# A recommendation tower: the Gram in eighths among lookups and layer 1, layer 2 turned, the last layer on VectorE, eight looked-up tables in the first block

## What was changed

- Tile layout: the Gram of a tile has one PSUM tensor, is made in eight parts, and is transposed by VectorE out of PSUM directly; `gram_sb` and its two copies are gone.
- In the loop, the Gram of the previous block's tile b stands in parts among the first lookups, and that of tile a among the matmuls of layer 1.
- The dense features arrive transposed from the host's layout and need no transposition on TensorE.
- Layer 2 makes samples x outputs: 4 matmuls of 256 columns per tile in place of 8 of 128. Bias, maximum and the product with `W_top3` are two VectorE instructions (`last_layer`).
- The first block looks up 8 tables and gathers the other two, so it gathers 18 rows per sample. The Gram and layer 2 of its last tile move into the loop, as everywhere; `end()` holds what is left behind the loop.

The core of the diff follows; removed lines stand in the functions above and are left out, as are the renumbered semaphores.

```diff
+    QUADS = [list(range(x, min(x + QUAD, F))) for x in range(NM, F, QUAD)] + [list(range(NM0, NM))]
+    FILLS = len(QUADS) - 1
+    EXTRA = FILLS
+    assert FILLS == 4
...
+    pair_order = [(0, q) for q in range(PAIRS0)]
+    MADE = (2, 0, 1, 3, 4)
     for s in range(1, S):
+        pair_order += [(s, q) for q in MADE]
...
+                    sp.wait_ge(mx_filled, mx_at["h1b", t - T] + 1)
+                sp.dma_start(dT[:, t % T, :], dense_columns[t]).then_inc(dense_in[t % T], 16)
...
             sp.dma_start(ids_sb[:, 0, :], ids_t[:, 0, :]).then_inc(ids_first_in, 16)
+            load_ids(0, 0)
...
             load_table(1)
...
+            for j in range(RAW, NM0 + 1):
                 load_table(j)
...
+                if j == 3:
+                    load_ids(0, 2)
+                if j == 5:
+                    load_ids(0, 3)
+                if j == 7:
+                    load_ids(1, 2)
+            raw_slot_free(sp, 7)
             sp.dma_start(w1s, W_top1[0:D, :]).then_inc(w1s_in, 16)
             sp.dma_start(w1, W_top1[D:D + Z, :].rearrange("(k p) n -> p k n", p=ZK)).then_inc(w1_in, 16)
...
+            load_table(9)
             load_ids(1, 0)
+            load_ids(1, 1)
+            raw_slot_free(sp, 9)
+            sp.dma_start(w2, W_top2.rearrange("(k p) n -> p k n", p=P)).then_inc(w2_in, 16)
+            load_ids(1, 3)
+            load_ids(1, 4)
+            load_dense(2)
...
+            def wait_lookup(s, q, first):
+                if first:
+                    if q >= 2:
+                        pe.wait_ge(looked_copied, q - 1)
+                    pe.wait_ge(onehot_ok, VC * q + VC)
+                else:
+                    if q != 1:
+                        pe.wait_ge(looked_copied, PAIRS * s - 1 + max(q - 1, 0))
+                    pe.wait_ge(onehot_ok, VC * PAIRS * s + VC * MADE.index(q))
...
+                for c in chunks:
+                    pe.matmul(lk[q % 2][:, h, :], table_hi[:, j, c, :], onehot[q % 3][:, c, BS * h:BS * h + BS],
+                              start=(c == 0), stop=False)
+                    last_mm = pe.matmul(lk[q % 2][:, h, :], table_lo[:, j, c, :], onehot[q % 3][:, c, BS * h:BS * h + BS],
+                                        start=False, stop=(c == VC - 1))
+                if h == 1 and chunks[-1] == VC - 1:
+                    last_mm.then_inc(looked_up, 1)
...
+            def gram(i, g):
+                for at in range(GT // 8 * g, GT // 8 * g + GT // 8):
+                    for c in range(GS):
+                        items = eT[:, P * i + GT * c + at, 0:ITEMS]
+                        last_mm = pe.matmul(gm[SLOT * c:SLOT * c + ITEMS, at, 0:ITEMS], items, items,
+                                            start=True, stop=True)
+                if g == 7:
+                    last_mm.then_inc(gram_done, 1)
...
+            def layer1_dense(i, m, parity):
+                pe.matmul(mx[parity][:, m % 2, :], w1s[:, P * m:P * m + P], dT[:, i, :], start=True, stop=False)
...
+            def layer1(m, ks, parity):
+                for k in ks:
+                    last_mm = pe.matmul(mx[parity][:, m % 2, :], w1[:, k, P * m:P * m + P], featsT[:, k, :],
+                                        start=False, stop=(k == ZC - 1))
+                if m % 2 == 1 and ks[-1] == ZC - 1:
+                    last_mm.then_inc(mx_filled, 1)
+            def layer2(k, parity):
+                last_mm = pe.matmul(mx[parity][:, 0:M2, :].rearrange("p m b -> p (m b)"), h1T[:, k, :], w2[:, k, :],
+                                    start=(k == 0), stop=(k == M1 - 1))
+                if k == M1 - 1:
+                    last_mm.then_inc(mx_filled, 1)
...
+            def first_block():
+                for j in range(NM0):
+                    if j % 2 == 0:
+                        wait_lookup(0, j // 2, True)
                     pe.wait_ge(hi_ok, j + 1)
                     pe.wait_ge(lo_ok, j + 1)
...
+                    if j in (3, 4, 5, 6, 7):
+                        first_turn(0, fills_of(0)[j - 3])
                 pe.wait_ge(gm_zero, 2)
+                pe.wait_ge(looked_copied, PAIRS0)
+                pe.wait_ge(turned_copied, len(fills_of(0)))
+                pe.wait_ge(dense_copied, 1)
+                for g in range(8):
+                    gram(0, g)
+                first_turn(1, EXTRA)
+                first_turn(1, 0)
+                turn_feats(0, 1, 0)
+                first_turn(1, 1)
                 pe.wait_ge(w1s_ok, 1)
                 pe.wait_ge(w1_in, 16)
+                pe.wait_ge(mx_copied, 1)
+                layer1_dense(0, 0, 1)
+                layer1(0, range(ZC), 1)
+                layer1_dense(0, 1, 1)
+                layer1(1, range(ZC), 1)
+                first_turn(1, 2)
+                layer1_dense(0, 2, 0)
+                layer1(2, range(ZC), 0)
+                layer1_dense(0, 3, 0)
+                layer1(3, range(ZC), 0)
+                first_turn(1, 3)
+                pe.wait_ge(w2_in, 16)
 
             def later_block(s):
+                pe.wait_ge(turned_copied, T * FILLS * s + T)
+                pe.wait_ge(dense_copied, T * s)
+                pe.wait_ge(gram_turned, T * s - 1)
+                for j in range(4):
+                    gram(1, 2 * j)
+                    if j % 2 == 0:
+                        wait_lookup(s, j // 2, False)
+                    if j == 3:
+                        gram(1, 7)
+                        look_up(j, range(VC))
+                        break
+                    look_up(j, range(0, 4))
+                    gram(1, 2 * j + 1)
+                    look_up(j, range(4, 8))
                     if j == 0:
...
+                            layer2(k, 1)
+                later_turn(s, 0, 0)
+                wait_lookup(s, 2, False)
+                look_up(4, range(VC))
+                look_up(5, range(VC))
+                later_turn(s, 0, 1)
+                wait_lookup(s, 3, False)
+                look_up(6, range(VC))
+                later_turn(s, 0, 2)
+                look_up(7, range(VC))
+                wait_lookup(s, 4, False)
+                look_up(8, range(VC))
+                later_turn(s, 0, 3)
+                look_up(9, range(VC))
+                turn_feats(1, T * s, 0)
+                pe.wait_ge(h2_taken, T * s - 1)
+                layer1_dense(1, 0, 1)
+                pe.wait_ge(looked_copied, PAIRS * s + PAIRS - 1)
+                pe.wait_ge(turned_copied, T * FILLS * s + T + FILLS)
+                pe.wait_ge(dense_copied, T * s + 1)
+                pe.wait_ge(gram_turned, T * s)
+                gram(0, 0)
+                pe.wait_ge(mx_copied, 6 * s - 2)
+                layer1(0, range(0, 1), 1)
+                gram(0, 1)
+                layer1(0, range(1, 3), 1)
+                gram(0, 2)
+                layer1_dense(1, 1, 1)
+                layer1(1, range(0, 1), 1)
+                gram(0, 3)
+                layer1(1, range(1, 3), 1)
+                gram(0, 4)
+                layer1_dense(1, 2, 0)
+                layer1(2, range(0, 1), 0)
+                gram(0, 5)
+                layer1(2, range(1, 3), 0)
+                gram(0, 6)
+                layer1_dense(1, 3, 0)
+                layer1(3, range(0, 1), 0)
+                gram(0, 7)
+                layer1(3, range(1, 3), 0)
+                later_turn(s, 1, 0)
+                later_turn(s, 1, 1)
+                pe.wait_ge(mx_copied, 6 * s)
+                for k in range(M1):
+                    layer2(k, 1)
+                later_turn(s, 1, 2)
+                turn_feats(0, T * s + 1, 0)
+                later_turn(s, 1, 3)
+                pe.wait_ge(h2_taken, T * s)
+                layer1_dense(0, 0, 1)
+                pe.wait_ge(mx_copied, 6 * s + 1)
+                layer1(0, range(ZC), 1)
+                layer1_dense(0, 1, 1)
+                layer1(1, range(ZC), 1)
+                layer1_dense(0, 2, 0)
+                layer1(2, range(ZC), 0)
+                layer1_dense(0, 3, 0)
+                layer1(3, range(ZC), 0)
...
+            def end():
+                pe.wait_ge(turned_copied, T * FILLS * S + T)
+                pe.wait_ge(dense_copied, T * S)
+                pe.wait_ge(gram_turned, T * S - 1)
+                for g in range(4):
+                    gram(1, g)
+                pe.wait_ge(mx_copied, 6 * S - 3)
+                for k in range(M1):
+                    layer2(k, 1)
+                for g in range(4, 8):
+                    gram(1, g)
+                turn_feats(1, T * S, 0)
+                pe.wait_ge(h2_taken, T * S - 1)
+                pe.wait_ge(mx_copied, 6 * S - 2)
+                for m in range(M1):
+                    layer1_dense(1, m, 1 - m // 2)
+                    layer1(m, range(ZC), 1 - m // 2)
+                pe.wait_ge(mx_copied, 6 * S - 1)
+                for k in range(M1):
+                    if k == 2:
+                        pe.wait_ge(mx_copied, 6 * S)
+                    layer2(k, 1)
...
```

(177 more changed lines are left out.)

256 lines of the change are left out of this document (51 added, 205 removed).

## What the kernel has to compute

```python
e = jnp.stack([tbl_0[ids[:, 0]], ..., tbl_25[ids[:, 25]]], axis=1)   # 2048 x 26 x 128
sd = jnp.einsum('bfd,bd->bf', e, dense)
ss = jnp.einsum('bfd,bgd->bfg', e, e)
z = jnp.concatenate([dense, sd, ss[:, iu, ju]], axis=1)              # iu < ju, 325 pairs
h = jnp.concatenate([z, dense], axis=1)                              # 607 features
h = jnp.maximum(h @ W_top1 + b_top1, 0.0)                            # 607 x 512
h = jnp.maximum(h @ W_top2 + b_top2, 0.0)                            # 512 x 256
y = h @ W_top3                                                       # 256 x 1
```

## Baseline

| what | value |
|---|---|
| time, median of 3 | 400.0 us (399.93 to 400.1) |
| the profiled execution, its own time | 402.9 us |
| its span in the profile | 400.8 us |
| mean granted clock of TensorE | 0.978 |
| busy: TensorE, VectorE, ScalarE, GpSimd | 87%, 67%, 34%, 62% |
| lookups of block 1 begin | 78.37 us |
| first Gram of blocks 2 and 3 begins | 147.28, 191.41 us (44.1 apart) |
| last Gram of the loop over, layer 2 begins | 385.40 us |
| eight compares of one pair of tables | 5.24 us |
| low parts of two tables | 2.27 us |

### One profiled run, no edit

How to read it: one execution, slowest core, us unless ns; L and a number is a source line. 1 busy time by engine, 2 the same in 40 slices (tenths; PEclk the granted TensorE clock), 3 DMA queues, 4 the chain that set the end, 5 groups by cost and what they waited for, 6 DMA issues and landing times.

```text
span 400.8 us, 14744 instructions
## 1 busy us (share of the span) xinstructions
PE 348.9 (87%) x6528; PEld 334.6 (83%) x6528; DVE 268.0 (67%) x477; ACT 136.2 (34%) x291; POOL 249.7 (62%) x263
## 2 busy tenths in 40 slices
PE   0668645899798989999899989999999989999986
PEld 0558535799698989899889989898989979899986
DVE  4999449778393948768485939587676939490220
ACT  3244221233253234333352325223342325233442
POOL 5887777777767673777577774767477765710000
PEclk9999986999999999999999999999999999999998
DMA  7667553423243222423142323323232413200000
GB/s 234 212 187 248 150 163 80 108 70 96 58 106 87 73 79 59 105 68 96 49 113 76 93 64 84 88 79 79 61 110 61 105 52 93 79 20 0 0 0 2
DMA packets 20403, 35.95 MB, mean 90 GB/s; under 512 B 6589, under 2 KB 9277, under 8 KB 20380
## 3 DMA queue, kind: packets, MB, share of 16 engines
q1 hardware_dynamic: 12188, 18.86, 16.2%
q0 software_dynamic: 8192, 16.79, 15.7%
HBM read 35.62 MB, written 0.01 MB: 89 GB/s over the span
## 4 chain that ended last, share of the span: by engine, by line
PE 79%; DVE 11%; issue 3%; DMA 3%; ACT 2%; SPq 1%; DVEq 0%
PE lk L322 17%; PE lk L324 17%; PE gm L355 13%; PE mx L382 11%; DVE onehot L581 8%; PE mx L394 7%; PE tp L341 7%; PE mx L378 4%; DMA idb<-in_id_columns_dram 3%; DVE table_lo L563 3%; PE mx L402 2%; PE mx L371 2%; ACT eT L473 1%; ACT h2T L508 0%; DVE gram_i L596 0%
## 5 line engine op out<-in xcount | busy, mean ns | idle before, releaser
L298 POOL DMA_INDIRECT rows<-in_tbl_dram,ids_sb x256 | 248.9, 972 | 102.7 <-issue 73.9
L581 DVE TENSOR_SCALAR onehot<-idb,row_of 128x513 fp32r<-128x513 int32 x320 | 211.3, 739 | 39.9 <-PE lk L324 23.7
L322 PE MATMUL lk<-onehot,table_hi 128*128 128x256 f32 x640 | 162.1, 293 | 22.5 <-DVE table_lo L563 18.1
L324 PE MATMUL lk<-onehot,table_lo 128*128 128x256 f32 x640 | 156.9, 285 | 0.0
L322 PEld LDWEIGHTS lk<-onehot,table_hi 128*128 128x128 f32 x640 | 123.5, 193 | 23.2 <-issue 21.4
L324 PEld LDWEIGHTS lk<-onehot,table_lo 128*128 128x128 f32 x640 | 123.2, 192 | 0.0
L355 PE MATMUL gm<-eT 128*27 128x27 f32 x4096 | 54.8, 194 | 19.3 <-issue 8.1
L355 PEld LDWEIGHTS gm<-eT 128*27 128x27 f32 x4096 | 45.3, 105 | 29.7 <-issue 27.1
L588 DVE COPY gram_sb<-gm 128x432 f32<-128x432 f32 x16 | 14.4, 900 | 78.4 <-PE gm L355 78.4
L481 ACT ACTIVATE eT<-tp 128x512 f32<-128x512 f32 (+1 forms) x80 | 46.0, 596 | 60.9 <-PE tp L341 60.8
L382 PE MATMUL mx<-featsT,weights 117*128 117x128 f32 x384 | 56.1, 284 | 0.5 <-issue 0.3
(11 more groups left out here) (29 smaller groups left out, 121.4 us busy)
## 6 DMA issues: line engine op xcount, KB each, us to landing
idb<-in_id_columns_dram SPq DMA_DIRECT2D x40, 258.0 KB, 3.4
weights<-in_tbl_dram SPq DMA_DIRECT2D x10, 512.0 KB, 3.7
rows<-in_tbl_dram,ids_sb POOLq DMA_INDIRECT x256
dense_sb<-in_r_dense_features_dram SPq DMA_DIRECT2D x16, 64.0 KB, 2.0
weights<-in_W_top_dram SPq DMA_DIRECT2D x1, 702.0 KB
weights<-in_W_top_dram SPq DMA_DIRECT2D x1, 512.0 KB, 6.7
gram_i<-in_W_top_dram SPq DMA_DIRECT2D x1, 256.0 KB, 4.0
weights<-in_W_top_dram SPq DMA_DIRECT2D x1, 256.0 KB, 2.7
```

Of the source, the lines that this page charges most:

```text
L298: pool.indirect_dma_start(rows[t % T][:, x - NM, :], None, tables[f], bass.IndirectOffsetOnAxis(ids_sb[:, t, f:f + 1], 0)).then_inc(rows_i ...
L322: pe.matmul(lk[q % 2][:, h, :], table_hi[:, j, c, :], onehot[u][:, c, BS * h:BS * h + BS], start=(c == 0), stop=False)
L324: last_mm = pe.matmul(lk[q % 2][:, h, :], table_lo[:, j, c, :], onehot[u][:, c, BS * h:BS * h + BS], start=False, stop=(c == VC - 1))
L581: dve.tensor_scalar(onehot[u][:, c, 0:IDP * IDW], idb[n % 2][:, :, 0:IDW], row_of[:, c:c + 1], None, ALU.is_equal).then_inc(onehot_ok, 1)
```

## On the chip

The kernel now needs 7.7% more time.

The changed kernel takes 430.6 us (428.9 to 432.6, four runs) against 400.0 us before: ratio 1.0775, interval 1.0721 to 1.0829. It is slower by 7.8%. The profiled execution took 431.2 us, with a span of 429.0.

A forecast was written before the change was run, and what follows sets the result against it. TensorE was taken to bound the steady blocks, VectorE the first block. 55 us to the loop + 7 x 41.0 + 19 behind it = 361, plus 4 for waits not found: 365 us, range 354 to 380.

The forecast's parts named there:

- First block: Before the loop: eight tables instead of ten and identifiers loaded before the weights; loop entered near 55 us instead of 78.4.
- Rounds of 41.0 us: Seven steady blocks of the loop: 44.3 us each before, 3.8 of savings counted, 3.3 taken, leaving 41.0.
- the gain from making the Gram in eighths: In the loop: Gram parts spread among long matmuls save 1.3 us for each of two Grams, less about 1.4.
- The 1.2 us that I counted as gained per round: In the loop: 1.3 us for each of two Grams, less about 1.4 for added changes between matmul shapes.
- The 1.4 us for changes between shapes: In each steady block: cost of the added changes between matmul shapes, taken off the gain of two Grams.
- the 0.5 us for each change: In the loop, if it ended slower: cost of the eighths per change of matmul shape.
- the slower case: Steady blocks: 0.5 us per shape change, feature turns held up 3 us by VectorE; 7 x 6 more, 426; chance 0.04.
- Last layer: In the loop: taking it off TensorE saves 8.7 us and 1.9 of idle over 16 tiles, 1.3 per block.
- dense turns: In the loop: not transposing the dense features on TensorE saves 0.3 us per block.
- the wait ahead of the Gram: In the loop: this wait goes, saving 1.0 us per block with its refill.
- Layer 2 turned: In the loop: twice the columns in half the matmuls, same cost per column; stays at 1.98 us, no gain.
- Tail of 19 us instead of 12: Behind the loop: Gram and layer 2 of the last tile, about 7 us with waits, move there; 12 becomes 19.

## Afterwards

### Why the prediction was wrong

The main cause of the 7.8% is where TensorE's loop lies in its program. The trace has its instructions coming in packets of 16 KB (13 of them are 0.21 MB), by the count 256 instructions each. The changed program has a shorter first block, so its loop, though itself shorter (1614 instructions against 1683), begins late in a packet and by the count with its offset of 60 reaches into an eighth, where the loop before touched seven. Each of its six returns loads the code anew: 66 instruction packets in the run against 13. With the loop moved by 115 instructions of padding and nothing else altered, the changed kernel took 383.6 us instead of 430.6, with 13 packets; with 256 instructions, one whole packet, it took 441.3, with 67. The kernel before, with none of the change and its loop moved by 154 instructions, went from 400.0 to 455.4 us, also with 67.

The forecast was a sum: 55 us up to the loop, seven rounds of TensorE's loop at 41.0, 19 us behind it, and 4 for waits not found. The step that failed is the rounds: they took 51.2 us.

Point by point:

- **The kernel was forecast at 365 us and took 430.6.** The sum took loading the loop's code at its returns to cost nothing, without a reason. It needed a term: 7.8 us for each of six returns, 47 us. At the return at 204.5 us this was 2.43 and 4.14 us of pause and then 4.6 us at 0.58 of the clock.
- **First block: loop entered at 55 instead of 78.4 us, since one pair of tables less is compared and split, and identifiers are loaded before the weights.** The mechanism was right, and the first matmuls of the loop began at 58.97. It came 4 us late: the fourth pair waited 7.19 us for a table, and the Gram of tile 0 began at 42.87 and was done near 47.7, not 45.
- **Rounds of 41.0 us.** Without the reloading (loop moved by 115 instructions) they last 43.4, against 44.3 before: 0.9 saved instead of 3.3. The step that failed here is the gain from making the Gram in eighths. The prediction compared a Gram of 4.88 us in the first round with one of 2.29 in the last, put the difference down to "TensorE standing without instructions", and expected that most of it would go when the Gram is spread among long matmuls. For the first round this was in part so: that Gram has a pause of 1.30 us in it, shortly behind an instruction packet that starts at 119.1 us. But such pauses stand in four Grams alone, those of the first block and the first round, where the code is run for the first time: between 123.5 and 390.8 us no packet starts in the kernel before. There a Gram still takes 3.70 to 4.03 us, and 2.35 to 2.36 in the last round. What is absent in the last round are the gathers: GpSimd is busy for 2.8 to 3.1 us of the Grams in the middle and not at all in those of the last round, and the DMA share is 0.18 to 0.38 against 0.00. Spreading did not recover it, and interleaving costs time of its own: with the Grams whole again, and the loop moved likewise, a round took 42.4 us. The 1.2 us that I counted as gained per round was about 1.0 lost. The 1.4 us for changes between shapes in that count, and the 0.5 us for each change in the slower case, were guesses that no run shows; what the runs show is the 1.0 for both Grams of a round together.
- **Last layer, dense turns and the wait ahead of the Gram: 2.6 us per round.** With the loop moved and the Grams whole again, the rounds are 1.9 us shorter than before, so about three quarters came of what these three were to bring together. No run parts them.
- **Layer 2 turned: no gain taken.** Right within 0.2 us per round. The 8 matmul records of 256 columns take 1.73 and 1.83 us for the two tiles where 16 of 128 took 1.98 and 1.79.
- **Tail of 19 us instead of 12.** Right: from the first Gram matmul behind the loop, at 409.49, to the end of the span are 19.5 us, and 18.0 with the loop moved.
- **The slower case, 426 us.** It lies near the time measured by luck, for reasons that the runs refute. It had the rounds 6 us longer by changes between matmul shapes and a late VectorE; the eighths cost about 1. The chance of 0.04 for slower was far too low, because the sum covered the work and the waits of the loop and not the loading of its code after it had moved.

The seven rounds of the changed kernel with its loop moved by 115 instructions add up: 60.2 us to the first Gram matmul of the loop, 7 x 43.4 = 303.8, and 18.0 behind it are 382.0, its span.

The Gram of the first round in the kernel before, behind its pause:

```profile
121.75 1.19 PE L355 MATMUL gm<-eT 128*27 128x27 f32 x91 [1.30 <-issue]
```

These are the windows of the same kernel over four later Grams, two of them in the last round (stretch and length, then busy time and count of TensorE, its weight loads, VectorE, ScalarE and GpSimd, then granted clock, DMA share, GB/s):

```profile
191.41:195.11 3.70, 3.37 (x257) 2.84 (x257) 0.00 (x0) 0.93 (x1) 2.83 (x3) 1.00 0.18 53
207.10:211.13 4.03, 3.59 (x257) 2.96 (x257) 1.75 (x3) 1.57 (x3) 3.12 (x4) 1.00 0.38 97
...
368.75:371.10 2.35, 2.35 (x257) 2.31 (x257) 0.00 (x0) 0.97 (x1) 0.00 (x0) 1.00 0.00 0
383.04:385.40 2.36, 2.36 (x258) 2.32 (x257) 0.00 (x0) 1.60 (x3) 0.00 (x0) 1.00 0.00 0
```

ScalarE's copies run in both kinds, so they are not the difference. Whether it is GpSimd's gathers, the transfers that they start, or something else that ends with them was not tried, so the cause of this part stays open.

### What to carry to other kernels

When a loop has a long body on one engine, count its instructions and where they begin and end in packets (here 16 KB, 256 instructions by the count), and look at the instruction queue of the profile: packets that rise from about one pass over the program (13 here) to several passes (66) were, in these kernels, the sign that each return loads the loop again. A change ahead of the loop, in code that runs once, can switch this on or off; here 115 instructions of padding took away 47 us, and 64 instructions less in the body 50, of which 3.7 are the work left out. Judge a change to such a kernel only with its loop where it is not reloaded: this one is 7.8% slower as it stands and 4.6% faster with its loop moved.

### What was not expected of the hardware

- The loops of the seven kernels have 1550 to 1683 instructions. The four that touch seven packets, by the count with its offset, have 12 or 13 packets on q8 in the whole run; the three that touch eight have 66 or 67. There was no middle state. Seven packets stayed loaded over six returns: between 123.5 and 390.8 us none starts on q8 in the kernel before.
- From one return to the next the three kernels that reload have nine packets on q8, each time: one more than the eight that the loop touches (6 x 9 and the 12 of the kernel with the shorter body are the 66). My guess from these counts is that the packet behind the loop is read ahead; a loop of seven would then need eight places, and one of eight nine. That fits every run here, and none was made to test it.
- A return with reloading costs more than its pauses. In the changed kernel it cost 7.8 us, 5.8 of them pauses and by estimate about 1.9 the lower clock behind them (0.58 for 4.6 us at 211.40). In the kernel before with its loop moved by 154 instructions it cost 7.9; there the pause at the return was 3.43 us in the round at 180.85, with 3.0 us at 0.51 of the clock behind it, and shorter stretches of "issue" stand further inside the round (such as 0.84 us at 177.50).
- The 128 small matmuls of 27 columns of a Gram (256 records) took 3.70 and 4.03 us in the kernel before while GpSimd gathered rows and 2.35 and 2.36 us after it had ended, at a granted clock of 1.00 in both (3.72 and 2.33 with the loop moved and the Grams whole).
- The satisfied waits of the padding were not free. With 115, 154 and 256 instructions of two waits each at the start, the first lookup began at 14.13, 18.36 and 29.55 us, which is 0.11 us for each instruction. Without them it began at 12.74 (13.45 in the kernel before, which is the one with 154) since it waited for its table, so most of 115 instructions is hidden there and little of 256.
